# Last stage: keys' low part contracted over 64 rows, two half-array matmuls in place of two full ones

**Profile.** How to read it: one execution, slowest core, us unless ns; L and a number is a source line. 1 busy time by engine, 2 the same in 40 slices (tenths; PEclk the granted TensorE clock), 3 DMA queues, 4 the chain that set the end, 5 groups by cost and what they waited for, 6 DMA issues and landing times.

```text
span 2552.1 us, 36636 instructions
## 1 busy us (share of the span) xinstructions
PE 2456.6 (96%) x13455; PEld 2146.5 (84%) x13455; DVE 1858.3 (73%) x2763; ACT 1063.6 (42%) x1477; POOL 531.8 (21%) x880
## 2 busy tenths in 40 slices
PE   5899999999999999999999999999989999999998
PEld 5779999878778888878888888888878999999997
DVE  4366999866776877777868768668677666776766
ACT  2233444443443534544534434444453443434443
POOL 0010444243544544542002011011020000000000
PEclk8789999999999999999999999999999999999999
DMA  5787999886887987977769678777673344444443
GB/s 199 227 275 272 356 376 382 309 278 236 280 291 247 322 298 240 321 261 261 275 225 304 243 231 293 255 230 280 206 269 143 148 161 168 161 151 148 167 162 115
DMA packets 194248, 623.11 MB, mean 244 GB/s; under 512 B 27176, under 2 KB 37904, under 8 KB 180272
## 3 DMA queue, kind: packets, MB, share of 16 engines
q1 hardware_dynamic: 139248, 412.35, 46.6%
q0 software_dynamic: 41056, 142.03, 16.5%
q10 hardware_dynamic: 13824, 67.12, 6.5%
HBM read 434.33 MB, written 186.55 MB: 243 GB/s over the span
## 4 chain that ended last, share of the span: by engine, by line
PE 81%; DMA 9%; DVE 6%; POOL 2%; ACT 1%; issue 1%; SPq 0%; ACTq 0%; DVEq 0%; POOLq 0%
PE bank L1243 41%; PE bank L1417 15%; PE bank L375 6%; PE bank L1472 4%; PE bank L1202 3%; DMA fr_xb<-in_xph 3%; PE bank L1213 2%; PE bank L1404 2%; DMA proj_ar<-scr_ca 2%; PE bank L357 1%; PE bank L1462 1%; DMA scr_kt<-proj_tq 1%; DVE fr_xl L559 1%; PE bank L1443 1%; PE bank L387 1%
## 5 line engine op out<-in xcount | busy, mean ns | idle before, releaser
L1243 PE MATMUL bank<-kh,proj_ah 128*128 128x512 f32 x1072 | 422.6, 394 | 2.7 <-DVE kl L1082 2.6
L1243 PE MATMUL bank<-kh,proj_al 128*128 128x512 f32 x1072 | 419.8, 392 | 0.0
L1243 PE MATMUL bank<-kl,proj_ah 128*128 128x512 f32 x1072 | 419.5, 391 | 0.0
L1417 PE MATMUL bank<-wts,att_zh 128*128 128x288 f32 x2048 | 365.7, 301 | 5.8 <-DVE att_zl L1608 3.0
L1417 PEld LDWEIGHTS bank<-wts,att_zh 128*128 128x128 f32 x2048 | 302.8, 190 | 9.4 <-issue 3.4
L1243 PE MATMUL bank<-kh,ah 128*128 128x512 f32 x720 | 283.0, 393 | 6.4 <-DVE kl L1082 6.4
L1243 PE MATMUL bank<-kh,al 128*128 128x512 f32 x720 | 282.6, 392 | 0.0
L1243 PE MATMUL bank<-kl,ah 128*128 128x512 f32 x720 | 281.4, 391 | 0.0
L1082 DVE TENSOR_TENSOR kl<-kr,kh 128x1024 fp32r<-128x1024 f32 x220 | 271.4, 1240 | 4.7 <-ACT kh L999 4.5
L999 ACT ACTIVATE kh<-kr 128x1024 fp32r<-128x1024 f32 x220 | 224.8, 1046 | 57.5 <-DMA kr<-scr_kt 33.6
L1243 PEld LDWEIGHTS bank<-kh,proj_ah 128*128 128x128 f32 x1072 | 201.6, 188 | 48.0 <-DVE kl L1082 4.4
(11 more groups left out here) (248 smaller groups left out, 4932.9 us busy)
## 6 DMA issues: line engine op xcount, KB each, us to landing
proj_ar<-scr_ca SPq DMA_DIRECT2D x134, 512.0 KB, 5.8
kr<-scr_kt SPq DMA_DIRECT2D x124, 512.0 KB, 7.1
kr<-in_kernel SPq DMA_DIRECT2D x92, 512.0 KB, 5.4
ar<-scr_ca SPq DMA_DIRECT2D x88, 512.0 KB, 5.3
fr_xb<-in_xph SPq DMA_DIRECT2D x32, 1024.0 KB, 9.1
scr_ca<-fr_sums SPq DMA_DIRECT2D x16, 2048.0 KB, 13.2
scr_z<-proj_zo ACTq DMA_DIRECT2D x64, 512.0 KB, 5.0
att_yz<-scr_yz POOLq DMA_DIRECT2D x32, 1024.0 KB, 5.1
```

The lines of the kernel that those rows point to most:

```text
L1243: mm = pe.matmul(out[:, :], lhs[s % NSLOT][:, kc, :], rhs[f % 2][:, kc, :], start=(ph in (0, 4, 5) and kc == 0 and lhs is a_hi_t and rhs i ...
L1417: mm = pe.matmul(u_ps[h][:, 0:HW], lhs[:, k, :], wts[:, k, w, h * HW:(h + 1) * HW], start=(k == 0 and lhs is zh and w == 0), stop=(k == KC ...
```

**Timings so far.**

| what | value |
|---|---|
| time, median of 3 runs | 2548.42 us (2545.76 to 2551.82) |
| profiled execution: its own time, its span | 2553.81 us, 2552.1 us |
| mean granted TensorE clock | 0.978 |
| TensorE matmuls busy, VectorE, ScalarE | 96%, 73%, 42% |
| chain that ended last | TensorE 81%, DMA 9%, VectorE 6%, ScalarE 1% |
| the score matmuls, first and last start | 1902.9 and 2529.4 us, 32 of each of four |
| mean weight load of the score matmuls | 186 to 189 ns |

**Computes.**

```python
query = hidden_states @ Wq.T                                  # 64 per row
router_scores = (query @ Wr.T) @ (aux_keys @ Wr.T).T / sqrt(48) + log_rel
top_scores, top_idx = top_k(router_scores, 8)
attn = query . aux_keys[top_idx] / sqrt(64) + log_rel[top_idx]
w = softmax(attn)
aux_out = ((w @ aux_values[top_idx]) @ Wvd.T) @ Wvu.T
out = hidden_states + gate * aux_out
```

**Change tried.** The rounded query is also written whole into a new tile qh. ScalarE writes qh (128 rows) and then the high part of qp (rows 0 to 63 only); VectorE takes the low part from qT and qh. The two matmuls with the keys' high part stay as they were. The two with the keys' low part now contract over 64 rows each: the keys' over rows 0 to 63, the router's over rows 64 to 127, with qh as the query's high part in both. The product of the two low parts is no longer formed. The order is now keys high, router high, keys low, router low.

```diff
+    qh = at.sb("qh", [P, P], F32R)
...
-            for keys in (kh, kl):
-                mm = pe.matmul(a_ps[:, :], qp[:, :], keys[:, :], start=(keys is kh), stop=(keys is kl))
-            mm.then_inc(a_mm, 1)
-            for keys in (mkh, mkl):
-                mm = pe.matmul(s_ps[:, :], qp[:, :], keys[:, :], start=(keys is mkh), stop=(keys is mkl))
-            mm.then_inc(s_mm, 1)
+            pe.matmul(a_ps[:, :], qp[:, :], kh[:, :], start=True, stop=False)
+            pe.matmul(s_ps[:, :], qp[:, :], mkh[:, :], start=True, stop=False)
+            pe.matmul(a_ps[:, :], qh[0:HP, :], kl[0:HP, :], start=False, stop=True).then_inc(a_mm, 1)
+            pe.matmul(s_ps[:, :], qh[HP:P, :], mkl[HP:P, :], start=False, stop=True).then_inc(s_mm, 1)
...
-            act.activation(qp[:, :], qT[:, :], ACT.Copy).then_inc(q_hi, 1)
+            act.activation(qh[:, :], qT[:, :], ACT.Copy)
+            act.activation(qp[0:HP, :], qT[0:HP, :], ACT.Copy).then_inc(q_hi, 1)
...
-            dve.tensor_tensor(qp[HP:P, :], qT[HP:P, :], qp[HP:P, :].bitcast(F32), ALU.subtract).then_inc(q_lo, 1)
+            dve.tensor_tensor(qp[HP:P, :], qT[HP:P, :], qh[HP:P, :].bitcast(F32), ALU.subtract).then_inc(q_lo, 1)
```

**Forecast.** TensorE was taken to bound the last stage; +6.8 us for the later signal less 3.5 us for half an overlap gave about +3 us, forecast 2551.0 us, between 2546.0 and 2557.0 us.

**Effect.** Run time stayed within half a per cent, up by 0.47%.

The changed kernel takes 2559.74 us (median of 6 runs, 2557.87 to 2565.21) against 2549.18 us for the kernel before (6 runs, 2544.64 to 2552.56). The ratio is 1.0047, with a 95% interval of 1.0033 to 1.0061: slower by 8 to 16 us. The profiled execution took 2558.81 us, its span is 2557.2 us, and the mean granted clock is 0.979, as before (0.978).

What follows compares the result with a forecast made beforehand.

Steps and rivals of the forecast that it cites:

- The delay: Last stage, ahead of the scores: ScalarE's second rounding before the signal idles TensorE 0.22 us a sample, 6.8 us over 31.
- The gain: Score matmuls, last stage: two half-height ones side by side save at most 0.22 us a sample; estimate half, 0.11, 3.5 us.
- The step that failed: Bounding the half-height score pair between full overlap, saving 0.22 us a sample (7 us over 32), and no overlap, saving nothing.
- the worst case: No overlap of the two half-height score matmuls while the signal comes later: about +7 us in all.

**Why the prediction was wrong.**

The kernel became 10.6 us slower (2559.74 against 2549.18 us). The pair of half-height matmuls (over 64 rows each, in place of two over 128) loses 0.17 us a sample, since going over to half height and back costs 0.40 us and standing side by side saves 0.23, and a second rounding makes the scores start 0.20 us later. In the last stage TensorE is the bound, and each of its samples went from 19.88 to 20.23 us.

- **The delay was seen and sized rightly.** The prediction said that a second rounding on ScalarE, put ahead of the signal, would move the scores by 0.22 us a sample, 6.8 us in all. The gap between the last expansion matmul and the first score matmul went from 0.38 to 0.58 us. With the half-height matmuls undone and the two roundings kept, a sample took 20.07 us, 0.19 more than before, and the kernel was slower by a ratio of 1.0022 (interval 1.0010 to 1.0035), 5.6 us.
- **The gain was right in its kind and too small in size.** The prediction gave two matmuls in the upper and lower rows half of an overlap, 0.11 us, since it took the second one's weight load to come behind the first one's start. They overlapped wholly: both loads and both matmuls started at 2333.26, and with both forced into the same rows a sample took 20.45 us in place of 20.23, so side by side saved 0.22 to 0.23 us. The Trainium skill, "TensorE: Matmul & The Clock Gate", Part 3, says that matmuls in distinct row groups start within about 4 ns of each other; the trace agrees to its 0.01 us.
- **The step that failed is the term that was missing.** The prediction bounded the pair between "saves 0.22 us" and "saves nothing", so the worst case was +7 us. It never priced going from 128 rows to 64 and back. Each such change costs 0.20 us. By the starts, about 0.09 lies before the first matmul with the new number of rows (0.32 us behind the one ahead in place of 0.23), whose weights are not loaded beside the matmul ahead of it, and 0.11 behind it (0.34 in place of 0.23 to 0.24), where that load stands in the open (the matmul's record lasts 0.50 us in place of 0.39). What TensorE does in the 0.09 us no run shows. Two changes make 0.40 us, the pair saves 0.23, and the net is 0.17 us a sample lost where 0.11 was put down as gained. With one matmul of the kernel before made half-height, and nothing else, a sample took 20.27 us instead of 19.88, that is 0.39 more with no saving, and the kernel was slower by a ratio of 1.0057 (interval 1.0039 to 1.0075). The Trainium skill, "TensorEngine Tiling (Array Packing)", section Tiling Modes, Key Properties, says that a change of tiling mode, not of the tile alone, drains TensorE. The trace fits that, though it does not show the draining itself: the half-height loads come after a wait of 0.36 us and the first full load behind them after one of 0.24 us, and the kernel before has neither wait.

The sum by these sizes is 0.20 + 0.17 = 0.37 us a sample, 11.5 us over 31 samples; the starts show 0.35, and the medians differ by 10.6 us. With the delay undone alone, a sample took 20.01 us, 0.13 more than before in place of 0.17; those 0.04 us came back among other matmuls and are not explained, and the time of that kernel (ratio 1.0014, interval 0.9998 to 1.0029) can't be told from no change. That the two parts act separately is shown by that kernel's trace (scores no longer late, the pair as dear as before), not by its time.

**What to carry to other kernels.**

Price a matmul over another number of rows by the distances between the starts around it, not by its own step: here a change from 128 rows to 64 or back cost 0.20 us each way, and a pair side by side saved 0.23 us, so by these numbers at least two pairs in a row would have to stand between the changes to gain anything (an estimate: 0.46 us saved against 0.40; no run shows it). And look at what is signalled before the bounding engine can start: work put ahead of a signal that is already late by 0.15 us cost its full 0.20 us a sample, while the same work put behind the signal left the gap ahead of the scores at 0.38 us, as it was.

**What the runs showed of the hardware.**

What was not expected: a half-height matmul with 512 columns is dearer than a full one when its neighbours are full, by 0.40 us against a step of 0.23 us. The loss sits at the change between 128 and 64 rows: two half-height matmuls in the same rows, one after the other, cost the same two changes (1.63 us from the first score matmul to the second expansion matmul) as one half-height matmul among three full ones (1.63 us; 1.23 with four full ones). While the number of rows stays the same, a weight load runs beside the matmul ahead of it: among full matmuls a load started at 2330.61, 0.08 us after the matmul ahead of it, and in the pair that shares rows 0 to 63 the second load started 0.11 us after the first one's matmul, while that was under way.
